# A prologue by row tiles: another order for graph 0's normalisation, its transposes, and the weight loads

### Which function is being tuned?

```python
h = jnp.maximum(_layernorm(x, axis=-1), 0.0)          # x: (16, 1024, 512)
query = jnp.einsum('bnd,od->bno', h, Wq_w) + Wq_b     # D = 512
keyt  = jnp.einsum('bnd,od->bno', h, Wk_w) + Wk_b
value = jnp.einsum('bnd,od->bno', h, Wv_w) + Wv_b
weight = jnp.einsum('bqd,bkd->bqk', query, keyt)
weight = adj * jnp.exp(weight)                        # adj: (16, 1024, 1024)
weight = weight / jnp.sum(weight, axis=2, keepdims=True)
return x + jnp.einsum('bqk,bkd->bqd', weight, value)
```

### Which lines change?

Graph 0 is handled in row tiles of 128 nodes instead of halves: two of a tile's four blocks are normalised by VectorE and two by ScalarE, then one transpose makes all four feature chunks of the tile, and V tile i waits for `hT_lo` of tile i alone. The statistics of the second half are moved ahead of the first normalisation. The weight and x loads go through the SyncE queue, in another order, but for two x loads; the biases are loaded as eight rows and transposed on TensorE. TensorE starts with ten products of a block of ones that nothing reads. The eight `values_lo`/`values_hi` steps, the Wv transposes and the weight products are interleaved in another order. Graphs 1 to 15 are as they were. The core of the diff:

```diff
+            load_wk(sp, 0)
+            load_wq(sp, 0)
             for g in range(2):
                 load_first_x(sp, 0, g)
-            load_wk(sp, 0)
             load_wk(sp, 1)
+            load_wq(sp, 1)
+            for g in range(QUADS):
+                load_first_x(sp, 1, g)
             load_wv(sp, 0)
-            for g in range(2):
-                load_first_x(sp, 1, g)
-            load_wk(sp, 2)
-            load_wk(sp, 3)
+            load_wv(sp, 2)
+            for c in range(2, CH):
+                load_wk(sp, c)
+                load_wq(sp, c)
...
+            def first_transpose(i):
+                dve.wait_ge(xn_ready, FIRST_EACH * (i + 1))
+                dve.wait_ge(first_xn_by_scalar, FIRST_EACH * (i + 1))
+                if i >= 2:
+                    dve.wait_ge(hT_lo_ready, i - 1)
+                blocks = xn[:, QUADS * i:QUADS * (i + 1)].rearrange("p n (r e) -> p e n r", e=CH)
+                dve.transpose(first_xnT(i).rearrange("p (e n c) -> p e n c", e=CH, c=SQ), blocks
+                              ).then_inc(xnT_ready, 1)
...
             variance(0, sum_bank, 0)
-            for e in range(CH - 1):
-                wvT_low(e)
-            dve.wait_ge(rstd_ready, 1)
-            normalise(first_blocks_by(FIRST_BY_VECTOR, 0, 0))
-            wvT_low(CH - 1)
             dve.wait_ge(x_loaded[1], 16 * QUADS)
             row_stats(range(BPH, BLOCKS))
             mean_sums(0, 1)
-            transpose_xn(0, 0)
-            transpose_xn(0, 1)
+            dve.wait_ge(rstd_ready, 1)
+            normalise(first_by_vector(0))
+            normalise(first_by_vector(1))
+            first_transpose(0)
+            first_transpose(1)
+            wvT_low(0)
+            first_hidden_lo(0)
+            wvT_low(1)
             deviations(0, sum_bank, 1)
-            hidden_lo(0, 0)
-            transpose_xn(0, 2)
+            first_hidden_lo(1)
+            normalise(first_by_vector(2))
+            first_transpose(2)
+            wvT_low(2)
+            wvT_low(3)
             variance(0, sum_bank, 1)
...
+            first_hidden_lo(2)
+            normalise(first_by_vector(3))
+            first_transpose(3)
+            first_hidden_lo(3)
             dve.wait_ge(rstd_ready, 2)
-            normalise(first_blocks_by(FIRST_BY_VECTOR, 1, 0))
-            hidden_half(0, 1)
+            normalise(first_by_vector(4))
+            normalise(first_by_vector(5))
+            first_transpose(4)
+            first_transpose(5)
+            first_hidden_lo(4)
+            normalise(first_by_vector(6))
+            first_transpose(6)
+            first_hidden_lo(5)
+            values_lo(0, 0)
+            normalise(first_by_vector(7))
+            first_transpose(7)
+            first_hidden_lo(6)
+            first_hidden_lo(7)
...
                 for i in range(TILES):
-                    if i % TPH == 0:
+                    if first:
+                        pe.wait_ge(hT_lo_ready, i + 1)
+                    elif i % TPH == 0:
...
-            weight_product(0, range(3))
+            pe.wait_ge(consts_ready, 1)
+            for _ in range(WARM_UP):
+                pe.matmul(work[:, 0, 0:P], ones[:, :], ones[:, :], start=True, stop=True)
+            weight_product(0, range(2))
...
+            pe.wait_ge(wvT_lo_ready, 1)
+            transpose_wv(2)
             weight_product(3, range(1))
             fold_variances(0, sum_bank, 1)
+            pe.wait_ge(wvT_lo_ready, 2)
+            transpose_wv(3)
             weight_product(3, range(1, CH))
             key_bias_row(2)
             key_bias_row(3)
```

More of the change, by code:

```diff
@@ L51, in adjacency_attention_kernel @@
     BPH = BLOCKS // HALVES
-    FIRST_BY_VECTOR = (9, 8)
-    FIRST_BY_SCALAR = tuple(BPH - n for n in FIRST_BY_VECTOR)
+    FIRST_EACH = QUADS // 2
+    WARM_UP = 10
     FIRST_NORMALISED, NORMALISED_EACH = 8, 4
@@ L59, in adjacency_attention_kernel @@
     MEAN_AT, VAR_AT = 64, 128
-    WV_BANK = (0, 2, 3, 0)
+    WV_BANK = (0, 2, 0, 2)
     SUM_BANK_0 = 3
-    C_BANK = 1
+    C_BANK, BIAS_BANK = 1, 2
     x_blocks = x.rearrange("b (M a c m) (g j) -> b M g c m a j", M=HALVES, a=QUADS, m=TPH, g=QUADS)
@@ L110, in adjacency_attention_kernel @@
         ones = sb("ones", [P, P])
-        bq_col = sb("bq_col", [P, CH])
-        bk_col = sb("bk_col", [P, CH])
+        bias_rows = unused[0:2 * CH, :]
+        bias_col = sb("bias_col", [P, 2 * CH])
+        bq_col, bk_col = bias_col[:, 0:CH], bias_col[:, CH:2 * CH]
         stats = sb("stats", [P, BLOCKS, 2, 3])
@@ L144, in adjacency_attention_kernel @@
         biases_loaded = sem("biases_loaded")
+        biasT_done = sem("biasT_done")
+        biasT_ready = sem("biasT_ready")
         wv_loaded = sem("wv_loaded")
@@ L220, in xn_normalised, with first_by_vector, first_by_scalar, tile_cols @@
         def xn_normalised(b, blocks):
[L222 to L227, removed]
+            return BLOCKS * b + blocks - TILES * FIRST_EACH
+        def first_by_vector(i):
+            return range(QUADS * i, QUADS * i + FIRST_EACH)
+        def first_by_scalar(i):
+            return range(QUADS * i + FIRST_EACH, QUADS * (i + 1))
+        def tile_cols(i):
+            return slice(i * P, (i + 1) * P)
         def xnT(b, g):
-            if isinstance(b, int) and b == 0:
-                return prob[:, g % 2]
             return spare[:, :] if g < CH else prob[:, g % RING]
+        def first_xnT(i):
+            return prob[:, i % 2]
         block = ctx.enter_context(nc.Block())
@@ L309, in graph @@
                     store_last_tiles()
+            load_wk(sp, 0)
+            load_wq(sp, 0)
             for g in range(2):
                 load_first_x(sp, 0, g)
-            load_wk(sp, 0)
             load_wk(sp, 1)
+            load_wq(sp, 1)
+            for g in range(QUADS):
+                load_first_x(sp, 1, g)
             load_wv(sp, 0)
-            for g in range(2):
-                load_first_x(sp, 1, g)
-            load_wk(sp, 2)
-            load_wk(sp, 3)
+            load_wv(sp, 2)
+            for c in range(2, CH):
+                load_wk(sp, c)
+                load_wq(sp, c)
             sp.dma_start(bv_rep[:, :], bv.rearrange("(a d) -> a d", a=1).partition_broadcast(P)
-                          ).then_inc(bv_loaded, 16)
+                         ).then_inc(bv_loaded, 16)
             sp.wait_ge(c_done, 1)
@@ L393, in first_normalisation, with add_bias_rows @@
                 shifts(norm_blocks(half))
-            first_normalisation(0)
-            for c in range(1, CH):
+            def add_bias_rows(c):
                 pool.wait_ge(bk_rows_ready, c + 1)
@@ L402, in _ @@
                                    ).then_inc(wq_bk_ready, 1)
+            first_normalisation(0)
+            add_bias_rows(1)
             first_normalisation(1)
+            add_bias_rows(2)
+            add_bias_rows(3)
             for e in range(CH):
@@ L427, in normalised_relu, with first_normalised, first_hidden_hi, values_hi @@
                                    ).then_inc(done, 1)
-            def first_normalised(half):
-                act.wait_ge(shift_ready, half + 1)
-                normalised_relu(first_blocks_by(FIRST_BY_SCALAR, half, FIRST_BY_VECTOR[half]), first_xn_by_scalar)
+            def first_normalised(i):
+                act.wait_ge(shift_ready, i // TPH + 1)
+                normalised_relu(first_by_scalar(i), first_xn_by_scalar)
+            def first_hidden_hi(i):
+                act.wait_ge(xnT_ready, i + 1)
+                act.activation(hT_hi[:, :, tile_cols(i)], first_xnT(i).rearrange("p (c r) -> p c r", c=CH), ACT.Relu
+                               ).then_inc(hT_hi_ready, 1)
+            def values_hi(b, i):
+                act.wait_ge(v_done, TILES * b + i + 1)
+                act.activation(v_hi[:, i], work[:, V_BANK[i]], ACT.Copy).then_inc(v_hi_ready, 1)
             def key_bias_rows(c):
                 act.wait_ge(wqk_loaded[c], 32)
-                act.activation(bk_rows[c], wq_in[:, c], ACT.Copy, scale=bk_col[:, c:c + 1]
+                act.activation(bk_rows[c].rearrange("q (e p) -> q e p", e=CH),
+                               wq_in[:, c].rearrange("q (p e) -> q e p", e=CH), ACT.Copy, scale=bk_col[:, c:c + 1]
                                ).then_inc(bk_rows_ready, 1)
@@ L459, in graph @@
                 for i in range(TILES):
[L460 to L464, removed]
+                    if not first or i > 0:
+                        values_hi(b, i)
+                    if first and 1 <= i < CH:
+                        weights_hi(i)
+                    if first and i == CH - 1:
                         query_terms()
@@ L497, in _ @@
                 load_first_x(act, 0, g)
[L498 to L511, removed]
+            for n, bias in enumerate((bq, bk)):
+                act.dma_start(bias_rows[n * CH:(n + 1) * CH, :], bias.rearrange("(c p) -> c p", p=P)
+                              ).then_inc(biases_loaded, 16)
+            act.wait_ge(biasT_done, 1)
```

(105 more changed lines are left out.)

### What does the profiler show before the change?

The page is one execution under the profiler, slowest core; times in us unless marked ns, Lnnn a source line. Parts: engine busy times, 40 slices in busy tenths (PEclk is TensorE's granted clock), DMA queues, the critical chain, the costliest instruction groups (busy, mean ns, idle before and its releaser), DMA issues.

```text
span 2133.3 us, 29380 instructions
## 1 busy us (share of the span) xinstructions
PE 2116.7 (99%) x9290; PEld 1746.1 (82%) x9290; DVE 1645.2 (77%) x3792; ACT 782.0 (37%) x1418; POOL 628.1 (29%) x406
## 2 busy tenths in 40 slices
PE   7999999999999999999999999999999999999999
PEld 5888888888888888888888888888888888888887
DVE  6877788777877778787677886778877787777855
ACT  4243342523325233252433424334242342523321
POOL 3140422404233042431414314042240423404222
PEclk9999999999999999999999999999999999999999
DMA  6333223333232332324231333323333223233211
GB/s 163 60 99 80 59 99 69 88 79 74 84 79 79 79 98 76 63 79 99 79 98 40 99 79 97 81 52 106 62 96 79 61 97 79 79 79 86 73 40 60
DMA packets 215390, 172.10 MB, mean 81 GB/s; under 512 B 8448, under 2 KB 205056, under 8 KB 207232
## 3 DMA queue, kind: packets, MB, share of 16 engines
q1 hardware_dynamic: 211280, 168.59, 31.4%
q10 hardware_dynamic: 4016, 2.63, 0.5%
HBM read 137.63 MB, written 33.55 MB: 80 GB/s over the span
## 4 chain that ended last, share of the span: by engine, by line
PE 99%; DVE 1%; DMA 0%; issue 0%; ACTq 0%; ACT 0%; DVEq 0%
PE work L848 22%; PE work L850 22%; PE work L849 22%; PE o_ps L850 11%; PE o_ps L848 11%; PE o_ps L849 11%; PE o_ps L956 1%; DMA adj_in<-in_L_gnn_Wq_w_dram 0%; DVE stats L550 0%; DVE xn L630 0%; DVE res L737 0%; DVE wvT_lo L802 0%; PE work L963 0%; ACTq L238 0%; PE o_ps L942 0%
## 5 line engine op out<-in xcount | busy, mean ns | idle before, releaser
L766 DVE TENSOR_TENSOR prob<-e_sb,prob 128x512 f32<-128x512 f32 x256 | 222.6, 869 | 267.4 <-ACT e_sb L479 265.7
L848 PE MATMUL work<-hT_hi,uT_hi 128*128 128x512 f32 x1024 | 398.3, 389 | 0.0
L849 PE MATMUL work<-hT_lo,uT_hi 128*128 128x512 f32 x1024 | 398.3, 389 | 0.0
L850 PE MATMUL work<-hT_hi,uT_lo 128*128 128x512 f32 x1024 | 398.3, 389 | 0.0
L848 PE MATMUL o_ps<-v_hi,pT_hi 128*128 128x512 f32 x1024 | 398.3, 389 | 0.0
L849 PE MATMUL o_ps<-v_lo,pT_hi 128*128 128x512 f32 x1024 | 398.3, 389 | 0.0
L850 PE MATMUL o_ps<-v_hi,pT_lo 128*128 128x512 f32 x1024 | 398.3, 389 | 0.0
L363 POOL TENSOR_TENSOR prob_sum<-prob 128x512 f32<-128x512 f32 x32 | 41.5, 1296 | 1035.1 <-DVE prob L766 1035.1
L363 POOL TENSOR_TENSOR prob_sum<-prob_sum,prob 128x512 f32<-128x512 f32 x192 | 264.5, 1378 | 225.8 <-DVE prob L766 225.8
L479 ACT ACTIVATE e_sb<-work,s_col 128x512 f32<-128x512 f32 x256 | 175.7, 686 | 393.2 <-PE work L850 392.5
L708 DVE STREAM_TRANSPOSE prob<-adj_in 128x512 f32<-128x512 f32 x256 | 280.9, 1097 | 1.2 <-POOL prob_sum L363 1.2
(11 more groups left out here) (89 smaller groups left out, 3039.5 us busy)
## 6 DMA issues: line engine op xcount, KB each, us to landing
adj_in<-in_adj_dram SPq DMA_DIRECT2D x256, 256.0 KB, 4.6
res<-in_x_dram SPq DMA_DIRECT2D x32, 1024.0 KB, 4.8
xn<-in_x_dram SPq DMA_DIRECT2D x124, 256.0 KB, 5.4
out_dram<-res SPq DMA_DIRECT2D x31, 1024.0 KB, 3.9
xn<-in_x_dram ACTq DMA_DIRECT2D x4, 256.0 KB, 9.9
adj_in<-in_L_gnn_Wk_w_dram SPq DMA_DIRECT2D x4, 256.0 KB, 9.6
adj_in<-in_L_gnn_Wq_w_dram ACTq DMA_DIRECT2D x4, 256.0 KB, 10.7
out_dram<-res SPq DMA_DIRECT2D x4, 256.0 KB, 2.7
```

The lines of the kernel that those rows point to most:

```text
L766: dve.tensor_tensor(prob[:, u % RING], e_sb[:, u % 2], prob[:, u % RING], ALU.mult).then_inc(prob_ready, 1)
L848: pe.matmul(out_ps, lhs_hi, rhs_hi, start=first, stop=False)
L849: pe.matmul(out_ps, lhs_hi, rhs_lo, start=False, stop=False)
L850: return pe.matmul(out_ps, lhs_lo, rhs_hi, start=False, stop=last)
```

### What were the times without the change?

| | |
|---|---|
| time, median of 3 runs | 2134.69 us (2134.62 to 2134.99) |
| profiled execution: time, span | 2135.05 us, 2133.3 us |
| TensorE matmul busy | 2116.7 us (99%) |
| VectorE, ScalarE, GpSimd busy | 77%, 37%, 29% |
| chain that ended last, by engine | TensorE 99%, VectorE 1% |

### What was expected?

TensorE was taken to bound the kernel, so the time moves with graph 0's eight V tiles: 2134.7 - 7.6 (V earlier) + 1.5 (stalls) = 2128.6 us, range 2124.5 to 2132.5.

### What happened to the run time?

Change in run time: -0.19%.

| | before | after |
|---|---|---|
| time, median of 20 runs | 2134.78 us (2133.96 to 2135.79) | 2130.87 us (2129.86 to 2131.90) |
| ratio after to before, 95% interval | | 0.9981 (0.9974 to 0.9987) |
| profiled execution: time, span | 2135.05, 2133.3 us | 2130.22, 2128.4 us |
| TensorE busy | 2116.7 us | 2117.0 us |
| first V matmul of graph 0 | 37.63 us | 30.42 us |

The kernel is faster by 3.9 us, 0.19%. In the two profiled executions the gain is 4.9 us of span, and it is complete at the first U matmul (61.83 - 56.93 = 4.90 us): nothing after it moved. V starts 7.2 us earlier, so 2.3 us were given back within the eight V tiles.

The account below looks back on a forecast made before the run.

Parts of the forecast that it names:

- The outcome that it held likeliest: Whole kernel: faster by over 0.2%, chance 0.74; within 0.2% had 0.21, slower 0.05.
- Main cause of the outcome: Graph 0, VectorE: second statistics run during the first power, about 15 to 19 us, instead of starting at 25.3 us.
- Start of V: Graph 0, first V matmul on TensorE: at about 30 us instead of 37.6, 7.6 us earlier.
- The sum of VectorE's work: Graph 0, from x landing at 8.5 us to the second variance: 20.9 us, so about 29.4 us.
- The feared late landing of the second half of x: One load queue: second x half near 22 us instead of 13, second variance behind 37 us, time about 2137 us.
- The step that failed: Graph 0's V tiles: stalls, mainly for VectorE's second values_lo near 46 us, take back 1.5 us.
- Two waits read wrongly: Graph 0, behind V's start: query_terms waits a little for ScalarE's weights_hi(0), within the 1.5 us of stalls.
- The landing of x: Graph 0's start: x lands at 8.5 us, where the sum of VectorE's work begins.
- The idle products: Start of TensorE: ten products lie in time in which TensorE waits anyway, effect zero.

### Why was the prediction right in direction and range, and 2.3 us short?

The prediction was 2128.6 us (2124.5 to 2132.5), 6.1 us faster; 2130.87 us was measured, 3.9 us faster. The outcome that it held likeliest, faster by over 0.2%, was missed by little: 0.19%. Between the two times lie 2.3 us, between the two gains 2.2 (the kernel before took 2134.78 us, not 2134.7). Of these, 0.4 lie in the start of V (7.2 us earlier by the profiles, 7.6 forecast) and 0.8 in the stalls behind it (2.3 us against 1.5). The other 1.0 us is by how much the medians differ less than the two profiled executions (3.9 against 4.9 us).

**Main cause of the outcome: right.** The forecast said that V of graph 0 starts earlier because VectorE makes the second half's statistics during the first power (GpSimd's reciprocal roots of the first half's variances) and not behind the first normalisation. They ran from 15.75 us instead of 25.17. With these statistics alone put back behind the first normalisation the kernel took 2134.14 us: 3.3 of the 3.9 us were gone. The rest of the change brings 1.0 us by that run, with an interval that includes none. This is a difference of two larger amounts: in the profile of that run V still started 3.3 us earlier than before (34.35 against 37.63 us), but the way from V to U was 2.0 us longer than before (26.19 against 24.20 us). Which part of the rest (row tiles, loads, the order of the weight steps) moved V, no run shows.

**Start of V: right, in part by luck.** About 30 us was forecast; 30.42 was measured (37.63 before). The sum of VectorE's work put the second variance at 29.4 us; it came at 28.92. Two misses offset each other in it. The sum began at x's landing at 8.5 us, and x landed at 9.16; and the chain from there took 19.8 us, not 20.9, as VectorE's waits for TensorE's folds came to 1.4 us (0.41 and 0.97) instead of 2.5. The feared late landing of the second half of x, near 22 us, did not come: VectorE waited 0.45 us for it and started at 15.75 us.

Of the 7.2 us, 5.97 lie ahead of TensorE's second fold of variances, the matmuls that add up VectorE's block sums (31.60 to 25.63 us), and 1.24 behind it, where six matmuls of weight products took 2.85 instead of 4.64 us. The forecast called these six about twice as slow as the fastest before; by this pair it was 1.6 times. TensorE's timeline of before, then of after:

```profile
31.60 0.39 PE L854 MATMUL work<-block_sum,fold 128*128 128x16 f32 x2 [1.43 <-DVE block_sum L612]
...
31.84 4.64 PE L956 MATMUL o_ps<-adj_in 128*128 128x512 f32 x6
```

```profile
25.63 0.40 PE L913 MATMUL work<-block_sum,fold 128*128 128x16 f32 x2 [0.45 <-DVE block_sum L641]
...
26.42 2.85 PE L1017 MATMUL o_ps<-adj_in 128*128 128x512 f32 x6
```

In that stretch the granted clock had been 0.66 before and is 1.00 after:

```profile
31.50:34.00 2.50, 2.40 (x5) 0.66 0.00 0
```

```profile
24.00:30.00 6.00, 5.55 (x19) 3.53 (x19) 5.83 (x16) 2.84 (x6) 0.84 (x1) 1.00 0.00 0
```

The first line is of the kernel before, TensorE alone; the second of the kernel after, where the clock is the third number from the end. TensorE had waited 1.4 us for VectorE's sums (and 1.0 us shortly before) in the one, and 0.45 us in the other.

**The step that failed: the size of the stalls behind V's start.** The prediction took 1.5 us off; the profile shows 2.3 us. It named the right engine, VectorE, and the right operation, the second `values_lo` (VectorE's low part of a V tile), but put it near 46 us; it ran from 47.84 to 48.5 us. Two of the four key terms (VectorE's products of `xn` and `c_block`) ahead of it took 1.3 us instead of 0.29, because they ran beside GpSimd's subtractions for `mT_lo`, the low part of the folded weights. Without these 2 us it would have come at about 45.8 us: the order of VectorE's work was read rightly, and the price of two operations was not. With three of these subtractions put off by 6 us the four key terms took 0.29 us each, V tile 5 did not wait, and the V tiles took 1.33 us less. The price could have been read in the kernel before, where a key term beside such a subtraction took 1.23 us. The Trainium skill's page "SBUF — State Buffer" (Who interferes with whom) says that a VectorE instruction with two SBUF inputs and a GpSimd instruction that reads SBUF hold a shared port exclusively, so that the later one blocks. The trace agrees: the slow key terms read two SBUF tiles and ended 0.15 us after GpSimd's operation, while `values_lo`, which reads PSUM and SBUF, took 0.68 us beside a GpSimd operation that started 0.1 us after it, as long as alone.

**Two waits read wrongly.** `query_terms` was expected to wait for ScalarE's first copies; it did not. It became 0.86 us shorter: with the new order of `wq_bk`, the row that these products load as weights, the loads took 191 ns each instead of 324. V tile 2's wait of 1.7 us for ScalarE's copies of `c_block`, out of the PSUM bank that this tile writes, was not foreseen. It costs nothing yet: with the key-bias product put into another bank that wait vanished, and V tile 5 waited 2.4 us instead of 1.2, since VectorE's chain set its start. That kernel was even slower (2132.73 us); in its profile TensorE's clock fell to 0.50 behind this longer single wait, which cost 1.6 us.

**The landing of x.** The sum began at x's landing at 8.5 us, as before. After, it was 9.16 us in the profile, and 9.45 to 10.46 us in the profiles of the six experiments, which have the same loads. In five of the six kernels that keep the change's order on VectorE up to V, the way from there to V took 21.2 to 21.3 us (21.9 in the one with the key-bias product in another bank), so a later landing passes into the time. This may be why the medians differ by 3.9 us where the two profiles differ by 4.9; it is not shown, as one execution of each kernel was profiled. Whether the weight loads, which now stand ahead of x in its queue, delay it was not tried.

**The idle products: about right.** They were forecast to cost and bring nothing. Without them the kernel took 2131.32 us, 0.45 us more, which the intervals do not part from zero.

### What carries over to other kernels?

When a prologue is reordered, follow the engine that sets its end until the main stage is saturated, not only until it starts: here a third of the earlier start was given back within 20 us. Price each operation of that chain beside what the other engines do at that moment; two VectorE operations of 0.29 us became 1.3 us beside GpSimd, and the trace of the kernel before already held such a pair. Of two waits behind one another, removing the first can lose time: the second grows, and here one pause of TensorE of 2.25 us cost it its clock, which two of 1.57 and 1.06 us had not.

### What did the runs show of the hardware?

In the kernel after, TensorE idled for 1.57 and 1.06 us within the V tiles, 9.6 us apart, and its granted clock stayed at 1.00. With the key-bias product in another PSUM bank it idled for 2.25 us once, and 3.3 us at 0.50, the level of 1.2 GHz, followed; with the second statistics back behind the first normalisation it idled for 2.20 us, and the stretches of 26 to 28 and 28 to 30 us behind it read 0.53 and 0.62. The length of one pause does not tell by itself. In the kernel before, pauses of 1.03 and 1.43 us with two weight products between them were followed by 0.66, and in the kernel with that product in another bank an earlier pause of 2.02 us (until 10.15 us) left the next four products at 2.11 us, as long as the four ahead of it. The Trainium skill's page "TensorE: Matmul & The Clock Gate" (Part 1: The HAM clock gate) has half rate as the state after idling and full rate as the state after activity; the two levels, 0.50 and 1.00, agree with these rows.

A weight load of 128x128 float32 took 324 ns where its columns lay four apart and 191 ns where they were adjacent, in the weight loads of `query_terms` before and after (line, engine, operation, shapes, count, then busy us and mean ns):

```profile
L942 PEld LDWEIGHTS o_ps<-ones,e_sb 128*128 128x128 f32 x8 | 1.9, 324 | 0.0
```

```profile
L1003 PEld LDWEIGHTS o_ps<-ones,e_sb 128*128 128x128 f32 x8 | 1.0, 191 | 0.1
```

The loads of the weight products, four apart in both kernels, took 320 and 314 ns there, those of the key-bias rows, adjacent in both, 190 and 190. ScalarE pays for the new order: its copies that put the rows summed into `wq_bk` in the new order took about 1.2 us instead of 0.7.
